# A four-layer sequence model on one core: new places for the side pieces, and prologue loads in four groups

### What does this kernel compute?

```python
# layer 0: two state-space scans (one over reversed time), E=512, N=16 states, R=64
ada = silu(c) @ Wada.T + bada;  shift, scale, gate = split(ada, 3)
skip = ln(x) * (1 + scale) + shift;  h = ln(skip)
mz = h @ Wz.T + bz;  mx = h @ Wx.T + bx
y1 = silu(mx) * ssm(mz @ Wc1.T + bc1);  y2 = silu(mx) * flip(ssm(flip(mz @ Wc2.T + bc2)))
x = x + gate * ((y1 + y2) @ Wf.T + bf + skip)
# ssm(u): dlt, Bm, Cm = split(u @ Wdbc.T); delta = softplus(dlt @ Wdt.T + bdt)
#   h_t = exp(delta_t * A) * h_(t-1) + delta_t * B_t * u_t;  y_t = sum_n h_t C_t;  y + u * Dp
# layer 1: the same kind of scan on permuted tokens, with a causal conv of 4 taps and a silu gate
# layer 2: softmax attention, 16 heads of 16, masked keys; modulated norm, silu, projection
# layer 3: linear attention, 8 heads of 32; modulated norm, silu, projection
```

### Which lines change?

The tables of places get new numbers (one line per engine and stage). The prologue's ten loads become four groups with a semaphore each: ada, fold, rest, and the weights from wf on, which only the first use of wf waits for; the order of columns in the weights tensor is changed to suit. The copy of itok and the gather masks move behind the modulation rows on VectorE. The loop runs 4 * DRAIN ticks past the last turn where it was 2 * DRAIN, so that late places are reached.

```diff
@@ -37,7 +37,7 @@
 CROW, BROW, DBC = R + 1, 96, 96 + N
 
 
-WEIGHTS = dict(wx=(DB, E), wf=(EB, D), wdbc0=(EB, DBC), wdbc1=(EB, DBC),
+WEIGHTS = dict(wdbc0=(EB, DBC), wdbc1=(EB, DBC), wx=(DB, E), wf=(EB, D),
                win=(DB, 2 * E), wdbc2=(EB, DBC), wout1=(EB, D),
                wq2=(DB, 4 * P), wk2=(DB, 4 * P), wv2=(DB, D), wo2=(DB, D),
                wq3=(DB, D), wk3=(DB, D), wv3=(DB, D), wo3=(DB, D))
@@ -76,7 +76,7 @@
 COFF, CTOT = offsets(COLUMNS)
 
 FIRST = """
-loaded consts cond_act ada_full ada_taken rows_ready rows_stored cols_full cols_taken alog_exp alog_done
+loaded_ada loaded_fold loaded_rest consts cond_act ada_full ada_taken rows_ready rows_stored cols_full cols_taken alog_exp alog_done
 fold_full fold_taken foldb_full foldb_done gather_ready dve_chain pool_chain
 """.split()
 SEMS = """
@@ -91,80 +91,80 @@
 xn_c xt_full_c xt_sb_c qk_full q_sb k_sb v2_full v2_sb s_full s_max mt_full mt_added st_full p_ready o_full_2
 ot_sb o_back o_taken_2 yn_2 yt_full_2 yt_sb_2 h_full_2 res_2 mask_in x3_in xn_d xt_full_d xt_sb_d q_full k_full v_full
 v3_sb q_sub q_exp k_sub k_exp qt_full qt_sb kt_full kt_sb bd_full bd_sb y3_full yn_3 yt_full_3 yt_sb_3
-h_full_3 res_3 out_done
+h_full_3 res_3 out_done weights_in
 """.split()
 
 
 PLACES = {
     "l0_in": {
-        "PE": (11, 14, 15, 24, 26, 30, 30, 40, 41, 42),
-        "ACT": (9, 10, 12, 20, 29, 40, 42),
-        "DVE": (-2, 8, 11, 16, 25),
-        "SP": (-4, -4),
+        "PE": (11, 14, 21, 26, 26, 30, 30, 41, 42, 42),
+        "ACT": (4, 9, 15, 24, 30, 37, 42),
+        "DVE": (-1, 8, 10, 28, 28),
+        "SP": (-15, 31),
     },
     "prep0": {
-        "PE": (45, 48, 49, 53, 60, 69, 70, 71),
-        "ACT": (48, 54, 55, 55, 55, 61, 61, 62, 70, 70, 70, 70),
-        "DVE": (60, 64, 68),
-        "SP": (56, 235),
+        "PE": (46, 48, 49, 50, 56, 69, 72, 73),
+        "ACT": (48, 49, 55, 56, 56, 61, 62, 62, 70, 71, 71, 73),
+        "DVE": (56, 64, 66),
+        "SP": (50, 297),
     },
     "prep1": {
-        "PE": (46, 49, 66, 70, 77, 89, 94, 101),
-        "ACT": (63, 69, 71, 73, 76, 78, 79, 87, 92, 93, 94, 96),
-        "DVE": (77, 89, 89),
-        "SP": (68, 170),
+        "PE": (46, 48, 63, 64, 78, 88, 92, 96),
+        "ACT": (58, 64, 72, 72, 75, 79, 80, 80, 89, 90, 92, 96),
+        "DVE": (78, 83, 86),
+        "SP": (84, 106),
     },
     "l0_mx": {
-        "PE": (83, 88, 93, 95, 96),
-        "ACT": (88, 96, 125),
-        "SP": (77, 91),
+        "PE": (85, 86, 90, 91, 96),
+        "ACT": (88, 93, 114),
+        "SP": (78, 80),
     },
     "l0_post": {
-        "PE": (43, 45, 72, 74, 76, 79, 80, 83),
-        "DVE": (45, 74, 82),
+        "PE": (43, 46, 74, 76, 79, 82, 82, 84),
+        "DVE": (45, 76, 84),
     },
     "l1_post": {
-        "PE": (0, 3, 6, 6, 6, 7, 9, 10, 11),
-        "ACT": (10,),
-        "DVE": (4, 4, 12),
-        "SP": (-27, -27),
+        "PE": (0, 2, 4, 6, 6, 6, 7, 8, 11),
+        "ACT": (9,),
+        "DVE": (2, 5, 10),
+        "SP": (-16, 149),
     },
     "l1_in": {
-        "PE": (6, 6, 9, 10, 15, 16, 21, 22, 23, 23, 25),
-        "ACT": (2, 10, 12, 17, 24, 25),
-        "DVE": (-4, 7, 12, 14, 14, 15, 15, 18, 18, 19, 21),
-        "SP": (54, 140),
+        "PE": (6, 6, 10, 10, 16, 17, 22, 22, 25, 26, 28),
+        "ACT": (6, 9, 13, 18, 23, 28),
+        "DVE": (5, 7, 11, 13, 13, 15, 16, 19, 20, 21, 22),
+        "SP": (6, 36),
     },
     "prep2": {
-        "PE": (26, 27, 32, 35, 38, 44, 45, 46),
-        "ACT": (31, 32, 36, 37, 37, 39, 40, 40, 44, 44, 44, 45),
+        "PE": (28, 31, 32, 34, 38, 43, 45, 46),
+        "ACT": (32, 32, 37, 37, 37, 40, 40, 41, 44, 44, 44, 45),
         "DVE": (38, 42, 44),
-        "SP": (33, 127),
+        "SP": (28, 106),
     },
     "l2a": {
-        "PE": (49, 50, 51, 53, 53, 55, 55, 57, 57, 59, 60, 61, 63, 68, 70, 72, 76, 78, 82, 84, 86),
-        "ACT": (46, 49, 52, 55, 61),
-        "DVE": (46, 47, 58, 59, 60, 63, 65, 70, 72, 74, 78, 80, 84, 88, 95),
-        "SP": (-40, -34, 100, 131),
+        "PE": (49, 50, 51, 52, 53, 53, 54, 55, 58, 59, 59, 61, 63, 67, 70, 72, 75, 81, 84, 89, 95),
+        "ACT": (47, 49, 53, 53, 61),
+        "DVE": (46, 49, 55, 55, 61, 63, 65, 70, 72, 74, 81, 83, 88, 95, 97),
+        "SP": (-32, 63, 97, 158),
     },
     "l2b": {
-        "PE": (2, 4, 12, 14, 14, 18, 21, 25, 26, 27, 29, 29, 32, 34, 37, 37, 39, 40, 40),
-        "ACT": (3, 13, 16, 25, 26, 27, 30, 36, 39, 40),
-        "DVE": (29, 42),
+        "PE": (2, 4, 11, 13, 13, 19, 19, 24, 24, 28, 30, 31, 34, 34, 35, 38, 39, 40, 42),
+        "ACT": (3, 14, 17, 23, 27, 27, 32, 36, 39, 40),
+        "DVE": (31, 42),
     },
     "l2_tail": {
-        "PE": (43, 44, 44, 48),
-        "ACT": (42, 44),
-        "DVE": (42, 43, 46),
+        "PE": (43, 43, 43, 44),
+        "ACT": (42, 43),
+        "DVE": (42, 43, 45),
     },
     "l3": {
-        "PE": (51, 52, 56, 58, 59, 62, 66, 68, 69, 70, 74),
-        "ACT": (50, 52, 60, 65, 66, 69, 70, 80),
-        "DVE": (50, 51, 58, 61, 63, 69, 71, 78, 80, 82, 102),
-        "SP": (6, 6, 99, 211),
+        "PE": (54, 55, 55, 56, 56, 64, 66, 68, 70, 71, 73),
+        "ACT": (52, 54, 63, 63, 67, 69, 71, 80),
+        "DVE": (51, 54, 56, 60, 69, 69, 73, 75, 76, 82, 91),
+        "SP": (8, 45, 93, 289),
     },
     "l3_tail": {
-        "PE": (84, 90, 92, 103),
+        "PE": (84, 87, 89, 90),
         "ACT": (87,),
     },
 }
@@ -186,6 +186,7 @@
         sem_nums = [v.num for v in S.values()]
         assert sem_nums == list(range(sem_nums[0], sem_nums[0] + len(SEMS)))
         all_sems = range(sem_nums[0], sem_nums[-1] + 1)
+        stage_only = range(sem_nums[0], sem_nums[-1])
 
         mod_rows = nc.dram_tensor("mod_rows", (B, 4 * D), F32, kind="Internal").ap()
         c_rows = nc.dram_tensor("c_rows", (3, N, T), F32, kind="Internal").ap()
@@ -246,19 +247,24 @@
             ones = sbp("ones", [1, B])
 
             with nc.Block() as block:
-                loads = [(W[:, :], dram["weights"]), (CO[:, :], dram["columns"]),
-                         (wdt_bias[:, :], dram["wdt_bias"]),
-                         (ada_w[:, :, :], dram["ada_w"]), (ada_b[:, :], dram["ada_b"]),
-                         (cond[:, :, :], dram["cond"]),
-                         (norm_rows[:, :, :], dram["norm_rows"].partition_broadcast(B)),
-                         (wz[:, :, :], dram["wz"]), (wc[:, :, :, :], dram["wc"]),
-                         (itok_i[:, :], dram["itok"].partition_broadcast(P))]
-                ALL_LOADED = 16 * len(loads)
+                early = WOFF["wf"][0]
+                ada = [(cond[:, :, :], dram["cond"]), (ada_b[:, :], dram["ada_b"]),
+                       (ada_w[:, :, :], dram["ada_w"]),
+                       (norm_rows[:, :, :], dram["norm_rows"].partition_broadcast(B))]
+                fold = [(wz[:, :, :], dram["wz"]), (wc[:, :, :, :], dram["wc"]), (CO[:, :], dram["columns"])]
+                rest = [(itok_i[:, :], dram["itok"].partition_broadcast(P)), (wdt_bias[:, :], dram["wdt_bias"]),
+                        (W[:, 0:early], dram["weights"][:, 0:early])]
+                ADA_LOADED, FOLD_LOADED, REST_LOADED = 16 * len(ada), 16 * len(fold), 16 * len(rest)
 
                 @block.sync
                 def _(sp):
-                    for dst, src in loads:
-                        sp.dma_start(dst, src).then_inc(S["loaded"], 16)
+                    for dst, src in ada:
+                        sp.dma_start(dst, src).then_inc(S["loaded_ada"], 16)
+                    for dst, src in fold:
+                        sp.dma_start(dst, src).then_inc(S["loaded_fold"], 16)
+                    for dst, src in rest:
+                        sp.dma_start(dst, src).then_inc(S["loaded_rest"], 16)
+                    sp.dma_start(W[:, early:WTOT], dram["weights"][:, early:WTOT]).then_inc(stage_sems["weights_in"], 16)
 
                     sp.wait_ge(S["rows_ready"], 1)
                     sp.dma_start(mod_rows, rows[:, 0:4, :].rearrange("b r d -> b (r d)")).then_inc(S["rows_stored"], 16)
@@ -295,7 +301,7 @@
 
                 @block.scalar
                 def _(act):
-                    act.wait_ge(S["loaded"], ALL_LOADED)
+                    act.wait_ge(S["loaded_ada"], ADA_LOADED)
                     nc.scalar.activation(cond_s[:, :, :], cond[:, :, :], ACT.Silu).then_inc(S["cond_act"], 1)
                     for j in range(NADA // 512):
                         act.wait_ge(S["ada_full"], j + 1)
@@ -304,13 +310,14 @@
                     for j, dst in enumerate((z1w, z1w, z2w, z2w)):
                         act.wait_ge(S["fold_full"], j + 1)
                         nc.scalar.activation(dst[:, j % 2, :], ps_x[:, j % 2, :], ACT.Copy).then_inc(S["fold_taken"], 1)
+                    act.wait_ge(S["loaded_fold"], FOLD_LOADED)
                     for s, a in enumerate((c["alog0"], c["alog1"], c["alog2"])):
                         nc.scalar.activation(acoef[:, s, :, :], a.rearrange("p (e n) -> p e n", n=N),
```

(22 more changed lines are left out.)

### What does the profiler show before the change?

How to read it: one execution, slowest core, us unless ns; L and a number is a source line. 1 busy time by engine, 2 the same in 40 slices (tenths; PEclk the granted TensorE clock), 3 DMA queues, 4 the chain that set the end, 5 groups by cost and what they waited for, 6 DMA issues and landing times.

```text
span 3850.0 us, 64705 instructions
## 1 busy us (share of the span) xinstructions
PE 3267.6 (85%) x22078; PEld 2693.0 (70%) x22078; DVE 2824.3 (73%) x3590; ACT 2918.2 (76%) x6624; POOL 2854.6 (74%) x3087
## 2 busy tenths in 40 slices
PE   4577788888888899888888999888888999887876
PEld 2456677777777778777777777777777777775643
DVE  0467778788787878788787878788787878784621
ACT  1568778887888788887888888888878888885522
POOL 0387989888787888888787888888787888882500
PEclk9799999999999999999999999999999999998876
DMA  4112222222221222222122222222222222221100
GB/s 164 45 55 78 76 70 78 72 65 79 61 80 60 76 65 68 74 64 79 57 75 64 78 65 68 73 64 82 58 74 65 78 65 66 72 67 35 42 2 10
DMA packets 140808, 257.09 MB, mean 67 GB/s; under 512 B 15905, under 2 KB 33313, under 8 KB 140081
## 3 DMA queue, kind: packets, MB, share of 16 engines
q1 hardware_dynamic: 140482, 252.95, 21.5%
HBM read 233.16 MB, written 5.05 MB: 62 GB/s over the span
## 4 chain that ended last, share of the span: by engine, by line
PE 42%; ACT 23%; DVE 12%; issue 8%; POOL 7%; DMA 2%; SPq 0%; DVEq 0%; POOLq 0%; ACTq 0%
PE ps_b L565 8%; PE ps_y L593 8%; ACT decay L630 8%; POOL g L684 5%; DVE hst L669 5%; PE ps_v L756 5%; ACT dbut L640 4%; PE ps_x L762 3%; PE ps_x L756 3%; PE ps_x L1265 3%; POOL dbut L649 2%; PE ps_x L1290 2%; ACT pT L1344 2%; DMA rows_bc<-mod_rows 2%; PE ps_x L765 2%
## 5 line engine op out<-in xcount | busy, mean ns | idle before, releaser
L684 POOL TENSOR_TENSOR g<-hst,c_bc 128x512 f32<-128x512 f32 x1536 | 1989.7, 1296 | 592.3 <-PE ps_y L593 410.0
L669 DVE TENSOR_TENSOR_SCAN hst<-decay,ps_b 128x512 f32<-128x512 f32 x1536 | 1831.6, 1211 | 502.4 <-PE ps_b L565 212.7
L630 ACT ACTIVATE decay<-delta,acoef 128x256 f32<-128x256 f32 x3072 | 1376.7, 498 | 7.3 <-DVE hst L669 6.7
L565 PE MATMUL ps_b<-ident,dbut 128*128 128x128 f32 x6144 | 956.0, 279 | 284.7 <-DVE hst L669 161.3
L649 POOL TENSOR_TENSOR dbut<-dut,bcm 128x256 f32<-128x256 f32 x1536 | 972.4, 633 | 201.7 <-ACT dut L855 201.7
L565 PEld LDWEIGHTS ps_b<-ident,dbut 128*128 128x128 f32 x6144 | 715.7, 143 | 367.2 <-issue 227.6
L593 PE MATMUL ps_y<-ident,g 128*128 128x128 f32 x6144 | 953.3, 279 | 7.4 <-POOL g L684 4.5
L593 PEld LDWEIGHTS ps_y<-ident,g 128*128 128x128 f32 x6144 | 752.4, 144 | 139.0 <-issue 41.7
L640 ACT ACTIVATE dbut<-dut,bcm 128x256 f32<-128x256 f32 x1536 | 766.7, 500 | 54.1 <-PE ps_b L565 50.2
L1290 PE MATMUL ps_x<-qT,kT 18*128 18x256 f32 x1024 | 160.1, 434 | 16.6 <-ACT pT L1344 15.7
L1344 ACT ACTIVATE pT<-ps_x 128x1024 f32<-128x1024 f32 x128 | 129.3, 1010 | 52.4 <-PE ps_x L1300 45.4
(11 more groups left out here) (192 smaller groups left out, 4082.3 us busy)
## 6 DMA issues: line engine op xcount, KB each, us to landing
c_bc<-c_rows SPq DMA_DIRECT2D x768, 256.0 KB, 3.2
rows_bc<-mod_rows SPq DMA_DIRECT2D x16, 384.0 KB, 4.5
weights<-in_weights_dram SPq DMA_DIRECT2D x1, 5792.0 KB
ada_w<-in_ada_w_dram SPq DMA_DIRECT2D x1, 5120.0 KB
x<-in_x_dram SPq DMA_DIRECT2D x16, 256.0 KB, 4.1
x0p<-x SPq DMA_DIRECT2D x16, 256.0 KB, 2.3
xr<-x SPq DMA_DIRECT2D x16, 256.0 KB, 3.6
x<-x SPq DMA_DIRECT2D x16, 256.0 KB, 2.6
```

The costliest lines, as they stand in the source:

```text
L565: last = nc.tensor.matmul(ps_b[:, u % 2, e * T + t * P:e * T + (t + 1) * P], dbut[:, u % NDBU, t, e * P:(e + 1) * P], ident[:, :], is_tran ...
L630: last = nc.scalar.activation(decay[:, u % (DA_AHEAD + 2), e, :], delta[s][:, eb, :], ACT.Exp, scale=acoef[:, s, eb, n:n + 1])
L669: nc.vector.tensor_tensor_scan(line(hst[:, u % NHST, :, :].rearrange("p e t -> p (e t)")), line(decay[:, u % (DA_AHEAD + 2), :, :].rearran ...
L684: nc.gpsimd.tensor_tensor(g[:, u % NG, :, :], hst[:, u % NHST, :, :], c_bc[:, k % NCB * CHUNK + n % CHUNK, :].unsqueeze(1) .broadcast_to([ ...
```

### What were the times without the change?

| | |
|---|---|
| time, median of 3 (us) | 3858.66 |
| the profiled execution's time / span (us) | 3851.72 / 3850.0 |
| PE busy | 3267.6 us (85%) |
| VectorE busy | 2824.3 us (73%) |
| ScalarE busy | 2918.2 us (76%) |
| GpSimd busy | 2854.6 us (74%) |
| granted TensorE clock, mean | 0.947 |
| bytes moved by DMA | 257.09 MB |

### Faster or slower?

Change in run time: -3.9%.

The changed kernel takes 3700.86 us (median of 4 runs, 3693.01 to 3710.73) against 3853.11 us before: ratio 0.9608, 95% interval 0.9575 to 0.9640. That is 152 us less; the forecast was 3788 us, some 70 us less.

What follows compares the result with a forecast made beforehand. It took no engine as saturated in the steady turns, with waits between engines usually ending late. From 3859 us it took 40 (load), 10 (wx) and 24 (prologue), giving 3785; it said 3788 us, between 3725 and 3840.

Steps and rivals of the forecast that it cites:

- small shifts of unknown sign; I give them zero: All moves other than the rows_bc load, the wx projection and the prologue: counted as 0 us.
- The load's term: VectorE's 68.4 us wait for rows_bc over 15 turns should vanish; 60% counted as gain, about 40 us.
- some 30 us between request and use: rows_bc load issued at tick -15, statistics at -1: the load gets some 30 us, so the wait should vanish.
- The wait for the wx projection: ScalarE's second half gets three ticks behind TensorE's wx; 10 us counted of a 90.9 us wait.
- The prologue's term: First load group of 5.42 MB lands in 14.4 us, later ones under modulation products: about 24 us off a serial head.
- the drains as unchanged: End of the kernel: the last two drains stay as they were.
- The way to a slower time: c_bc loads queue on SyncE; GpSimd's wait grows about 8 us a turn, time about 3905 us; slower: chance 0.06.

Runs made afterwards that it cites:

- the stall put back: Changed kernel with SyncE's l0_in places back at (-4, -4) and VectorE's first l0_in place back at -2: 3756.19 us, ratio 0.9747.
- 0.9753: Kernel before with the new prologue, the early rows_bc load and the silu of act_x at tick 114 for 125: 3762.02 us, ratio 0.9753.

### Why was the prediction right or wrong?

**What made the kernel faster.** Two things: VectorE no longer stands for the rows_bc load at the end of each turn, and the other new places shorten the turn elsewhere. The stall is the largest single cause. The change asks for the load 11 ticks earlier and lets the statistics wait one tick longer; the wait fell from 68.4 to 11.0 us in the whole span. With the earlier request alone the kernel before became 68 us faster; added to the new prologue the same request took off 47 us; with both places put back in the changed kernel it took 3756 us, 55 us more. So this part is worth 47 to 68 of the 152 us. The places beyond it are worth about 80 us.

**The step that failed is "small shifts of unknown sign; I give them zero".** Of everything but the prologue, the rows_bc load and the wx projection the prediction said this. With the prologue and the early load alone the kernel took 0.9817 of the time before, the changed kernel 0.9608: about 80 us lie in the places that got nothing (and, for a part that was not run by itself, in VectorE's one tick). One piece of that was run: the silu of act_x, with a table load on either side, holds ScalarE for 3.6 us. It stood four ticks behind the 4.7 us block of layer 1's silus, and VectorE waited 2.3 and 4.2 us for decays. Moved to tick 18 alone, it took 24 us off, of which at most about half is that wait; the rest lies where TensorE's lower clock came less often, and whether the move brings that about is not shown. The wait could be read in the trace before, 207.7 us in the whole span for decays, a row that the prediction passed over.

**The load's term was too small.** The prediction took 60% of the wait, 40 us, in the belief that other waits would take its place. At the place of the stall nearly all came off: the last four ticks of a turn went from 11.7 to 7.4 us with the early request alone and from 11.5 to 7.4 us on top of the new prologue. What differs is the rest of the turn: in the first case another 1.5 us were won at ticks 40 to 47, where TensorE spent less time at its lower clock, in the second 1.8 us were given back over the turn. So in the second case a part was taken back, as the prediction had expected, and by what is not shown. While VectorE stood for 5.4 us, TensorE and ScalarE ran dry after some 3 to 4 us and stood too, because each engine's order is fixed and its lead over the scans is only two units.

**The load did not get the time that the prediction gave it.** It counted some 30 us between request and use. In the changed kernel SyncE asked at 1472.1 us and the statistics began at 1488.3, 16 us, since the copy of x0p stands ahead in SyncE's order and waits for the residual. It was enough, as such a load lands 4.4 us after its issue (the median).

**The wait for the wx projection was counted as a cause of its own.** The prediction put 10 us on TensorE's new ticks for it, reading them as three ticks of distance; they are two (91 and 93). With the early load alone, and no place of that stage moved, ScalarE's wait there already fell from 90.9 to 29.3 us: it was mostly the same stall, read a second time in another engine's row. The new ticks shorten the wait too: it was 22.2 us in the changed kernel with the stall put back. What that is worth in time was not run.

**The prologue's term came true and did not add.** The prediction said 24 us from loading the modulation weights first. TensorE's first product starts at 18.9 us instead of 39.6, and with the new prologue alone the kernel took 3826 against 3847 us. But put together with the early load it gave nothing: ratio 0.9817 together, 0.9819 for the load alone, with intervals of 0.002 to 0.003 either way. The turns took 2.8 us more each, most of it where TensorE's clock stood at its lower level for 89 instead of 41 us of twelve turns. The prediction had no term for the clock. Its three terms sum to 74 us, and prologue and early load together measured 71 us; that is luck, since the load gave more than its term, the prologue nothing on top, and the wx projection was not in that kernel.

**What stays open** is the last 56 us (0.9753 to 0.9608). By the scans they lie mostly at ticks 40 to 47 (3.6 us a turn, of which 2.8 us also show in turns without any time at the lower clock), 48 to 79 (3.6 us) and 0 to 15 (1.8 us), less 2.8 us given back at 80 to 91 and 0.9 at 32 to 39. A kernel that gave ScalarE one or two ticks more behind TensorE in five stages was 45 us slower, with VectorE's convolution waiting 59.9 us for a copy where it had waited 3.2; and the changed kernel with the attention layers' places put back took 3911 us, more than before. The new tables pay as a whole; which of their other moves carry the 56 us is not shown. The drain got longer and not shorter: the last scans of layer 1 start 12 us later behind their turn, where the prediction took the drains as unchanged.

**The way to a slower time didn't come.** The prediction feared that SyncE, with its loads crowded at ticks 78 to 84, would bring the c_bc rows late, at 8 us a turn. GpSimd's wait for them was 23.3 us in the whole span after, 19.3 us of it a single wait; it was 52.8 us before, and 53.3 with the early load alone. The crowd was there (x0p, rows_bc and three c_bc loads left within about 5 us behind the residual), but the rows still landed ahead of their use.

### What carries over to other kernels?

In a kernel of fixed instruction orders, look first for a wait that lasts longer than the other engines' lead, so that all of them end up standing. Here such a wait came off nearly whole where it stood, and the total moved by 47 to 68 us for 68.4 us of it, so give it a range and not a discount. Count the rows of other engines that show the same stall only once. Then list the slots where one engine is blocked longer than the lead it has built up, and keep two such blocks further apart than the time in which the lead is refilled. Don't call a list of moved places zero because their signs are unknown: here they were the larger half. When a middle piece is moved later, look at its consumer too, and don't judge half a table of places from a run with the other half old.

### What did the runs show of the hardware?

- The same instructions took one of three times, by the clock alone. In the kernels with the old places of ticks 40 to 47 (before, prologue alone, load alone, both together) those ticks took 23.7 us with no time at the lower clock (1.2 GHz), 25.3 to 25.4 us with 3.4 us of it, and 27.0 to 27.1 us with 6.8 us: in 48 turns, no other value. Each microsecond at the lower clock cost half a microsecond there. The Trainium skill, page "TensorE: Matmul & The Clock Gate", section "Terms", gives the penalty as the time at the lower clock times one minus its ratio, a half here; the traces agree where TensorE is what the turn waits for. At ticks 0 to 7 the kernel before had 39 us of it in twelve turns, and the kernel with the early load alone none, and the ticks were not shorter (16.4 us a turn before, 16.9 with the load): there it cost nothing.
- How often the turns fall to the lower clock can differ at the same places. With the early load alone ticks 40 to 47 had such time in 2 of 12 turns, with the new prologue added in 9 of 12; the prologue alone (9) and the kernel before (8) did not differ. So a gain of 0.5% in a serial head was gone from the total. It isn't one odd execution: the mean clock was 0.954 to 0.959 in the four runs with the load alone and 0.951 to 0.954 in the four with both. What sets it stays open; the two kernels ran on different chips, on which the kernel before showed 0.946 to 0.954 and 0.945 to 0.950.
- A table load showed as 1.28 us, and the instruction behind it began at once (1404.51 + 1.28, next start 1405.81). The Trainium skill, page "ScalarE: Activation LUTs", section "What ACT_TABLE_LOAD costs", states about 1.28 us for the load, which agrees, and 1.38 us more for a drain at each switch. Neither the load ahead of the silu nor the one behind it shows such a drain, as the instruction ahead of each had ended just before (1402.12 and 1404.49); the measurement decides, 2.6 us for the pair of switches around a silu.
